# Attention scores as three 64-row products for two heads interleaved in the array's row halves

## What was changed

For each pair of heads and each 128 queries, the scores of both heads are made together: three products of 64 rows per head and per 512 keys (high-high, high-low, low-high), taken in turn from partitions 0 to 63 and 64 to 127 and straight from the projection's split results, which get a second buffer. The stacked copies are gone, and so is the low-low product that they brought along. The steps are ordered head by head within a pair; the scores are issued every second step for two steps, after the exponentials of all steps before. ScalarE's exponential of a step comes ahead of the high parts of the step two before, DVE takes two maxima in one step, and the products with V and the copies to `AT` come in the second half of every group of four steps, shifted by three and four.

```diff
-            kHL = sb("kHL", [P, 2, KEYS], F32R)
-            qHL = sb("qHL", [P, 2, S], F32R)
-
-            K2 = [[sb(f"K2{i}{j}", [P, KEYS], F32R) for j in range(2)] for i in range(2)]
-            Q2 = [[sb(f"Q2{i}{j}", [P, 2, S], F32R) for j in range(2)] for i in range(2)]
+            kHL = [sb(f"kHL{i}", [P, 2, KEYS], F32R) for i in range(2)]
+            qHL = [sb(f"qHL{i}", [P, 2, S], F32R) for i in range(2)]
...
-            score_at = {4: 0, 6: 1}
+            max_at = {4: 0, 6: 1}
+            pair_of = lambda t: t // (2 * TB)
+            tile_of = lambda t: t // 2 % TB
+            group_of = lambda t: t // 4
+            closes = lambda t: 0 <= t < STEPS and t % 4 >= 2
+            opens = lambda t: t >= 4 and t % 4 < 2
...
-                    def stack(b, p):
-
-                        arrived = kq_in[p % 2]
-                        sp.wait_ge(proj_l, b * PROJ + 3 * p + 3)
-                        for j in range(2):
-                            for part in range(2):
-                                half = (part + j) % 2
-                                sp.dma_start(K2[p % 2][j][half * DH:(half + 1) * DH, :].bitcast(F32),
-                                             kHL[j * DH:(j + 1) * DH, part, :].bitcast(F32)).then_inc(arrived, 16)
-                        sp.wait_ge(proj_l, b * PROJ + 3 * p + 4)
-                        for j in range(2):
-                            for half in range(2):
-                                sp.dma_start(Q2[p % 2][j][half * DH:(half + 1) * DH, :, :].bitcast(F32),
-                                             qHL[j * DH:(j + 1) * DH, :, :].bitcast(F32)).then_inc(arrived, 16)
-
                     def body(b, last):
-                        for p in range(1, HP):
-                            stack(b, p)
+                        sp.wait_ge(proj_l, b * PROJ + PROJ + 1)
...
                     def scores(b, t):
-                        h, q = t // TB, t % TB
-                        p, j = h // 2, h % 2
+                        p, q = pair_of(t), tile_of(t)
                         if t % (2 * TB) == 0:
-                            pe.wait_ge(kq_in[p % 2], b * (HP // 2 * KQ) + (p // 2 + 1) * KQ)
+                            pe.wait_ge(proj_l, b * PROJ + 3 * p + 4)
                         if t >= 2:
-                            pe.wait_ge(s_exp, b * STEPS + t - 1)
+                            pe.wait_ge(s_exp, b * STEPS + t)
+                        parts = ((0, 0), (0, 1), (1, 0))
                         for c in range(2):
-                            for part in range(2):
-                                mm = pe.matmul(ps[:, 2 * (t % 2) + c, :], Q2[p % 2][j][:, part, q * P:(q + 1) * P],
-                                               K2[p % 2][j][:, c * 512:(c + 1) * 512], start=part == 0, stop=part == 1)
-                        mm.then_inc(s_ps, 1)
+                            for n, (i, k) in enumerate(parts):
+                                for j in range(2):
+                                    rows = slice(j * DH, (j + 1) * DH)
+                                    mm = pe.matmul(ps[:, 2 * j + c, :], qHL[p % 2][rows, i, q * P:(q + 1) * P],
+                                                   kHL[p % 2][rows, k, c * 512:(c + 1) * 512],
+                                                   start=n == 0, stop=n == len(parts) - 1)
+                                    if c == 1 and n == len(parts) - 1:
+                                        mm.then_inc(s_ps, 1)
...
-                    def attend(b, d):
-                        h = d // 2
-                        pe.wait_ge(s_pl, b * TURN + 4 * d + 6)
-                        pe.wait_ge(o_sb, b * DOUBLES + d + 1)
+                    def attend(b, t):
+                        g, j = group_of(t), t % 2
+                        h = 2 * pair_of(t) + j
+                        pe.wait_ge(s_pl, b * TURN + 2 * t + 4)
+                        pe.wait_ge(o_sb, b * DOUBLES + 2 * g + j + 1)
                         for c in range(KT):
                             for n, A in enumerate((Ph, Pl)):
-                                mm = pe.matmul(ps[:, BO, 0:2 * P], V2[:, c, h, :], A[d % 2][:, c, :],
+                                mm = pe.matmul(ps[:, BO, 0:2 * P], V2[:, c, h, :], A[j][:, c, :],
                                                start=c == 0 and n == 0, stop=c == KT - 1 and n == 1)
                         mm.then_inc(o_ps, 1)
...
-                            if c in score_at:
-                                if score_at[c] == 0:
-                                    pe.wait_ge(y_add, b * TB + 1)
-                                scores(b, score_at[c])
+                            if c == 4:
+                                pe.wait_ge(y_add, b * TB + 1)
+                                scores(b, 0)
                         for t in range(STEPS + 4):
-                            if 2 <= t < STEPS:
+                            if 2 <= t < STEPS and t % 2 == 0:
                                 scores(b, t)
                             if made_in(t, last):
                                 project(b, project_at[t])
@@ -1325,8 +1312,8 @@
                                 pe.wait_ge(v_l, b * KT + KT)
                             if 2 <= t < STEPS + 2:
                                 turn(b, t - 2)
-                            if t >= 4 and t % 2 == 0:
-                                attend(b, (t - 4) // 2)
+                            if closes(t - 3):
+                                attend(b, t - 3)
...
-                            if t >= 4 and t % 2 == 0 and g == 0:
-                                act.wait_ge(o_ps, b * DOUBLES + t // 2 - 1)
-                            act.copy(Ph[(t // 2) % 2][:, 4 * g:4 * g + 4, (t % 2) * P:(t % 2 + 1) * P],
+                            if opens(t) and g == 0:
+                                act.wait_ge(o_ps, b * DOUBLES + 2 * (group_of(t) - 1) + t % 2 + 1)
+                            act.copy(Ph[t % 2][:, 4 * g:4 * g + 4, (t // 2 % 2) * P:(t // 2 % 2 + 1) * P],
...
                         for t in range(STEPS + 2):
+                            if 2 <= t < STEPS:
+                                softmax_exp(b, t)
                             if t >= 2:
                                 turned_high(b, t - 2)
-                            if 2 <= t < STEPS:
-                                softmax_exp(b, t)
                             if made_in(t, last):
...
                     def turned_low(b, t):
                         for g in range(2):
                             e.wait_ge(s_ph, b * TURN + 2 * t + g + 1)
-                            if t >= 4 and t % 2 == 0 and g == 0:
-                                e.wait_ge(o_ps, b * DOUBLES + t // 2 - 1)
-                            dst = (slice(None), slice(4 * g, 4 * g + 4), slice((t % 2) * P, (t % 2 + 1) * P))
-                            e.tensor_tensor(Pl[(t // 2) % 2][dst], ps[:, BTA + g, :].rearrange("p (c q) -> p c q", q=P),
-                                            Ph[(t // 2) % 2][dst].bitcast(F32), ALU.subtract).then_inc(s_pl, 1)
-
-                    def copy_o(b, d):
-                        h, q = d // 2, d % 2
-                        e.wait_ge(o_ps, b * DOUBLES + d + 1)
+                            if opens(t) and g == 0:
+                                e.wait_ge(o_ps, b * DOUBLES + 2 * (group_of(t) - 1) + t % 2 + 1)
+                            half = t // 2 % 2
+                            dst = (slice(None), slice(4 * g, 4 * g + 4), slice(half * P, (half + 1) * P))
+                            e.tensor_tensor(Pl[t % 2][dst], ps[:, BTA + g, :].rearrange("p (c q) -> p c q", q=P),
+                                            Ph[t % 2][dst].bitcast(F32), ALU.subtract).then_inc(s_pl, 1)
+
+                    def copy_o(b, t):
+                        h, q = 2 * pair_of(t) + t % 2, tile_of(t) // 2
+                        e.wait_ge(o_ps, b * DOUBLES + 2 * group_of(t) + t % 2 + 1)
                         e.tensor_copy(AT[:, h, q * 2 * P:(q + 1) * 2 * P], ps[:, BO, 0:2 * P]).then_inc(o_sb, 1)
...
                         inverse(b, 0)
                         for t in range(STEPS + 4):
                             if 2 <= t < STEPS + 1:
                                 inverse(b, t - 1)
-                            if 2 <= t < STEPS:
+                            if 2 <= t < STEPS and t % 2 == 0:
                                 row_max(b, t)
+                                row_max(b, t + 1)
                             if 2 <= t < STEPS + 2:
                                 turned_low(b, t - 2)
                             if made_in(t, last):
                                 split_low(b, project_at[t])
-                            if t >= 5 and t % 2 == 1:
-                                copy_o(b, (t - 5) // 2)
+                            if closes(t - 4):
+                                copy_o(b, t - 4)
```

(26 more changed lines are left out.)

## The computation

```python
x = x + tanh(g_xattn[0]) * retention(layernorm(x), ctx, ...)
x = x + tanh(g_ffn[0]) * moe_top1(layernorm(x), ...)
x = x + tanh(g_xattn[1]) * _L1_xattn_ref(ctx_1024, layernorm(x), ...)   # this block
x = x + tanh(g_ffn[1]) * moe_top2(layernorm(x), ...)

def _L1_xattn_ref(x, latents, ...):          # x: 4 x 512 x 256, latents: 4 x 512 x 256
    xn = layer_norm(x, ln_media_w, ln_media_b); zn = layer_norm(latents, ln_lat_w, ln_lat_b)
    q = (zn @ Wq)                            # 8 heads of 64, 512 queries
    kv_in = concatenate([xn, zn], axis=1)    # 1024 keys
    k, v = kv_in @ Wk, kv_in @ Wv
    sim = einsum('bhqd,bhfd->bhqf', q * 64 ** -0.5, k)
    out = einsum('bhqf,bhfd->bhqd', softmax(sim), v)
    return merge_heads(out) @ Wout
```

## The kernel as it stood

| | us or share |
|---|---|
| time, median of 3 runs | 1532.57 (1527.21 to 1535.13) |
| profiled execution | 1535.13 |
| its span | 1535.2 |
| TensorE busy, whole span | 1225.8 (80%) |
| DVE / ScalarE / GpSimd busy, whole span | 1097.0 (71%) / 828.9 (54%) / 769.5 (50%) |
| 600 to 1000 us of the span: TensorE busy in each 200 us | 189.96 and 190.39 |
| the same: DVE / ScalarE busy | 132.27 and 144.80 / 108.04 and 118.39 |
| the same: granted TensorE clock, share of full | 0.97 and 0.99 |
| score products (L1285): x512, mean of one | 0.404 |
| stacked copies of K and Q: 64 issues of each, to landing | 4.4 (median) |

### Profiler output for the unedited kernel

The page is one execution under the profiler, slowest core; times in us unless marked ns, Lnnn a source line. Parts: engine busy times, 40 slices in busy tenths (PEclk is TensorE's granted clock), DMA queues, the critical chain, the costliest instruction groups (busy, mean ns, idle before and its releaser), DMA issues. The chain is left out here.

```text
span 1535.2 us, 25561 instructions
## 1 busy us (share of the span) xinstructions
PE 1225.8 (80%) x7244; PEld 1049.2 (68%) x7244; DVE 1097.0 (71%) x1855; ACT 828.9 (54%) x1500; POOL 769.5 (50%) x518
## 2 busy tenths in 40 slices
PE   7986688888832899999999999998567777777773
PEld 4665576676621688878877887887557767777772
DVE  5677788778758488568837883886478777777772
ACT  2115666767723367456726672774246666666661
POOL 0002577677740155235514550553038888888883
PEclk9985799999975899999999999999589999999997
DMA  8312555655633343222322331430844111111112
GB/s 309 134 56 110 212 195 202 212 186 188 214 128 115 86 107 111 57 57 56 110 58 56 84 110 28 92 74 1 336 140 133 27 27 27 27 27 27 27 27 69
DMA packets 52357, 162.84 MB, mean 106 GB/s; under 512 B 6832, under 2 KB 25008, under 8 KB 43536
## 3 DMA queue, kind: packets, MB, share of 16 engines
q1 hardware_dynamic: 42048, 145.27, 29.9%
q0 software_dynamic: 9792, 16.52, 5.4%
q10 hardware_dynamic: 432, 0.01, 0.0%
HBM read 105.29 MB, written 23.99 MB: 84 GB/s over the span
## 5 line engine op out<-in xcount | busy, mean ns | idle before, releaser
L1469 POOL TENSOR_TENSOR p_Pr<-p_Pr,p_rden 128x1024 f32<-128x1024 f32 x128 | 242.3, 1894 | 358.3 <-DVE p_rden L1407 358.3
L764 PE MATMUL ps<-e_Ws,e_xT 128*128 128x342 f32 (+1 forms) x1488 | 312.5, 358 | 27.2 <-DVE e_xT L901 27.2
L764 PEld LDWEIGHTS ps<-e_Ws,e_xT 128*128 128x128 f32 x1488 | 249.0, 191 | 52.4 <-DVE e_xT L901 23.4
L764 PE MATMUL ps<-e_Ws,e_aT 128*128 128x256 f32 (+1 forms) x1254 | 179.8, 290 | 110.1 <-POOL e_Ws L993 71.8
L764 PEld LDWEIGHTS ps<-e_Ws,e_aT 128*128 128x128 f32 (+1 forms) x1254 | 157.1, 190 | 140.6 <-issue 120.9
L896 DVE TENSOR_TENSOR e_Ws<-W_all,e_Ws 128x684 fp32r<-128x684 f32 x156 | 189.1, 1232 | 38.2 <-ACT e_Ws L833 38.2
L1365 ACT CAST p_Ph<-ps 128x512 fp32r<-128x512 f32 x256 | 138.3, 591 | 124.0 <-PE ps L1294 123.7
L833 ACT CAST e_Ws<-W_all 128x684 fp32r (+1 forms) x234 | 172.9, 791 | 25.7 <-PEq L463 24.6
L896 DVE TENSOR_TENSOR e_Ws<-e_W,e_Ws 128x1024 fp32r<-128x1024 f32 x92 | 146.8, 1615 | 49.3 <-ACT e_Ws L833 48.8
L1415 DVE TENSOR_TENSOR p_Pl<-ps,p_Ph 128x512 fp32r<-128x512 f32 x256 | 163.9, 681 | 24.1 <-ACT p_Ph L1365 24.1
L1402 DVE TENSOR_REDUCE p_nmax<-ps 128x1 f32<-128x1024 f32 x128 | 155.0, 1211 | 18.7 <-PE ps L1285 18.6
(11 more groups left out here) (187 smaller groups left out, 2089.4 us busy)
## 6 DMA issues: line engine op xcount, KB each, us to landing
e_W<-in_We SPq DMA_DIRECT2D x46, 1024.0 KB, 5.0
W_all<-in_We SPq DMA_DIRECT2D x8, 2136.0 KB, 14.2
p_K<-p_kHL SPq DMA_DIRECT2D x64, 256.0 KB, 4.4
p_Q<-p_qHL SPq DMA_DIRECT2D x64, 256.0 KB, 4.4
W_down<-in_We SPq DMA_DIRECT2D x1, 8192.0 KB, 24.1
kv_in<-kv_t SPq DMA_DIRECT2D x3, 2048.0 KB, 10.3
normed<-t_XN SPq DMA_DIRECT2D x8, 512.0 KB, 6.6
X<-in_x SPq DMA_DIRECT2D x1, 2048.0 KB, 12.1
```

Of the source, the lines that this page charges most:

```text
L764: mm = pe.matmul(out, lhs(i, k), rhs(j, k), start=start and m == 0, stop=stop and m == len(parts) - 1)
L1469: pool.tensor_tensor(Pr[t % 3][:], Pr[t % 3][:], rden[:, t:t + 1].broadcast_to([P, KEYS]), ALU.mult).then_inc(s_norm, 1)
```

## Measured

New time over old: 1.1197, so slower.

The kernel takes 1716.95 us (median of 4 runs, 1714.73 to 1718.81) against 1533.8 us before, a ratio of 1.1197 with a 95% interval of 1.117 to 1.1224. The prediction said 1650 us with 1710 as the upper end: the direction and most of the size came true, the range did not hold the time.

A forecast was written before the change was run, and what follows sets the result against it. TensorE bounded the stage before; the new order was expected to bind after. Four steps take 18.0 us against 13.8, over 28 groups 118 us more, giving 1650 us, 8 in 10 between 1595 and 1710.

The forecast's parts named there:

- That TensorE bounded the stage before, and that the order and not the work would decide: Attention stage: two tiles took 6.9 us of TensorE without a gap; after the change the engines' order was expected to bind.
- The gain of the row halves: Score products on TensorE: a pair needs six slots, 1.4 us instead of 1.85 us, if the halves run together; 0.45 us less.
- The chain of the first pair of four steps: From a score pair's start through maxima, exponential, casts, low part and turn to the end of attend: 8.8 us.
- The chain to the copy of the second pair: Second pair, scores to the end of the AT copy that the odd head's attend needs: 6.5 us.
- What follows the copy: Attend and turn after the AT copy take 2.8 us, ending at about 9.2 us; four steps about 18.0 us.
- a lower clock in the gaps: A lower TensorE clock in the new gaps would also add time; no size was given.
- The other side: Engines run ahead of the waits, TensorE stays the bound, 64 pairs save 0.45 us each: 1504 us; chance of faster 0.05.

## Looking back

### Why the prediction missed its range

The main cause of the slowdown is the place of DVE's copy of the attend result to `AT`. Two attends now follow each other in neighbouring steps through a single output bank, and the copy that frees it stands at the end of DVE's step, behind the scores' maxima, ScalarE's exponential and the split of the turn. TensorE waits 97.8 us for it and then mostly works at the lower clock. With the copy moved to the start of the step and nothing else changed, the kernel took 1593.87 us instead of 1716.95 us: 123 of the 183 us. Of these, 85 us were idle time of TensorE and 38 us busy time.

In what follows a step is 128 queries of one head, a pair is two steps whose scores are made together, and two pairs make a group of four steps. The "odd attend" is the second of the two attends of a group and falls into its second pair.

- **That TensorE bounded the stage before, and that the order and not the work would decide.** Right. DVE, ScalarE and GpSimd have nearly the same busy time before and after (1097.0 and 1103.4 us for DVE); TensorE's idle time at scores, turns and attends rose from 23.5 to 164.3 us.
- **The gain of the row halves.** The prediction gave a pair of score sets six slots, 1.4 us against 1.85 us. Measured, the next instruction starts 1.59 us after the pair's first against 1.94 us (0.93 and 1.01) for two sets before, so 0.35 us saved instead of 0.45, 22 us over the 64 pairs instead of 29 us. The first slot takes 0.34 us and the last 0.32 us, the four between about 0.23 us; the prediction took 0.23 us for all six. The products run two at a time. The Trainium skill says so in "TensorEngine Tiling (Array Packing)", section "Key Properties": row tiles are independent, and different tiles can load weights and multiply in parallel. The trace agrees, with two starts in each slot.
- **The chain of the first pair of four steps.** 8.8 us predicted, 8.9 us measured in the mean. Taking it apart further: with the copy to `AT` moved to the start of DVE's step, high parts ahead of the exponential in even steps brought 17 us more (1576.71 us), so the exponential ahead of the split does hold up the turn, as the prediction said. In the kernel before, that order alone cost 161 us (1693.47 us against 1532.69 us, the kernel before measured beside it). Put back in the changed kernel it gives no gain but 60 us more (1777.11 us), since the next scores then wait for the exponential, 64.4 us in all.
- **The chain to the copy of the second pair.** 6.5 us predicted from the scores' start to the end of the copy. Measured, the odd attend starts after 6.4 us, and after 7.0 us in the 11 of 28 groups where a projection's low part stands ahead of the copy. The prediction named that low part and gave it no time.
- **What follows the copy: the step that failed.** The prediction took attend and turn after the gap at 2.8 us, their length in the kernel before, and so the pair at 9.2 us and four steps at 18.0 us. It said that a lower clock in the gaps "would also add" and put that at nothing in its sum. Measured, TensorE stands for 3.75 or 2.9 us before the odd attend. After that, attend and turn take 2.97 us where the granted clock stays at 1.00, 5.42 us where it is 0.50 (1.2 instead of 2.4 GHz) throughout, and 4.4 us in the mean. The pair takes 11.0 us and the four steps 19.9 us in the mean. The missing term is thus 1.4 us for each of the 28 groups that the prediction counted, 39 us, which brings 1650 us to 1689 us. When TensorE was kept at work through 12 of these gaps with products nobody used, attend and turn in a filled pair took 3.0 us at a clock of 1.00, these pairs shrank from 11.1 to 9.4 us in the mean, and the kernel took 1700.67 us, less time with more work.

  Smaller terms of the same sum make up most of the rest of the 67 us between 1650 and 1717 us: four steps took 13.5 us before in the mean, not 13.8 us (9 us over 28 groups), attend and turn take 2.97 us after a gap even at the full clock, not 2.8 us (5 us), the copy comes 0.5 us later in 11 groups (6 us), and the first pair is 0.1 us longer (2 us). These are estimates from the means of 24 groups.

  The Trainium skill describes such a case in "TensorE: Matmul & The Clock Gate", section "HAM oscillation — how this bites in real kernels": a kernel that waits between bursts of products can throttle in each wait and start each burst cold. The trace agrees in part. After all 17 gaps of 3.75 us the clock was at its lower level in some or all of the work that followed, after gaps of 2.9 us in 6 of 11, and after a wait of 1.28 us at 761.33 us of the span the turn kept its full-clock length of 1.25 us.
- **The other side.** That the engines run ahead and the kernel ends at 1504 us did not come; even without the late copy TensorE waits 70.4 us at its turns, nearly all of it for low parts, and the kernel stays 3.8% above the kernel before.

What stays open is a division of the last 44 us, between 1576.71 us with the early copy and high parts first in even steps, and 1532.69 us for the kernel before. The trace of that run shows 39.3 us of waits for low parts, but no run removed them.

### What to carry to other kernels

When a reordering makes two producers of one buffer neighbours, look where in its engine's list the instruction stands that frees the buffer: a 0.42 us copy at the end of a step cost 123 us here, and moving it cost nothing that shows. Before saying that an order is absorbed, write down the loop of in-order engines (here maximum, exponential, split, next maximum) and compare its length with the work of the engine that bounds the stage. And where a wait of several us on TensorE is foreseen, price the work behind it at both clock levels seen in the trace, and take a mean over several gaps before multiplying: one gap gave 2.6 us here, all of them 1.4 us each.

### What the runs showed of the hardware

The clock took about 43 of the 183 us, by an estimate from the time that TensorE was at work at the lower level in this stage (101 us against 16 us). Filling 12 of the gaps with products that lead nowhere took that time down to 67 us and made the kernel 16 us faster. Equal gaps did not cost the same: after 2.9 us without work, attend and turn ran at the full clock in 5 of 11 cases and partly at the lower one in 6. The twelve products of the two row halves started two at a time in six slots even when they were listed three for one half and then three for the other, which had been expected to cost 30 to 80 us and cost nothing that one run shows (1720.85 us against 1716.95 us).
